# A DLRM tower: two tables gathered instead of looked up for the first halves, a gather wait dropped, lookup copies moved to ScalarE

## The edit

Tables 4 and 7 are no longer looked up in the front. Instead GpSimd gathers them, table 4 for halves 0 and 1 and table 7 for halves 0 to 2, into a part of h1, which gives five more gathers and a sixth transpose group in those halves. Their splits come last in the front, and their first lookup is the one after half 1 or 2. GpSimd's wait for a gram at the first group of each half from 2 on is taken out. After the front all lookup copies are ScalarE's, and the copies of transposes alternate by group: VectorE has the even ones, ScalarE the odd ones.

```diff
-LOOKUPS = [(ks, 0, m + 1) for m in range(WINDOW) for ks in OWN[m]]
+LOOKUPS = [(ks, 0, m + 1) for m in range(WINDOW) for ks in OWN[m] if len(ks) == 2]
...
+LATE = {ks[0]: m for m in range(WINDOW) for ks in OWN[m] if len(ks) == 1}
+SPLITS = [k for k in range(HOT) if k not in LATE] + list(LATE)
+EXTRA = [[k for k, m in LATE.items() if h <= m] for h in range(max(LATE.values()) + 1)]
+EXTRA_IDS = [(h, k) for h, ks in enumerate(EXTRA) for k in ks]
+def groups_of(h):
+    return range(NG + (h < len(EXTRA)))
+FRONT_ORDER = [("lookup", 0), ("lookup", 1), ("transpose", 0, 0), ("transpose", 0, 1), ("lookup", 2),
+               ("transpose", 0, 2), ("transpose", 0, 3), ("transpose", 0, 4), ("transpose", 0, 5), ("lookup", 3)]
...
 def on_scalar(fill):
-    return fill < FRONT_FILLS or fill % 2 == 1
+    what, _, which = FILLS[fill]
+    return fill < FRONT_FILLS or what == "lookup" or which % 2 == 1
...
+        def extra_row(h, k):
+            at = (h % 2 * len(LATE) + list(LATE).index(k)) * D
+            return h1[:, 2:4, :].rearrange("p m s -> p (m s)")[:, at:at + D]
...
-                    if h >= 2 and g == 0:
-
-                        last = (h - 1) * SETS - 1
-                        pool.wait_ge(gram_full[last % BANKS], last // BANKS + 1)
...
+                if h < len(EXTRA):
+                    if h >= 2:
+
+                        n = transpose_fill(h - 2, NG)
+                        pool.wait_ge(col_full[n % BANKS], n // BANKS + 1)
+                    for k in EXTRA[h]:
+                        at = HALVES * GATHERED + EXTRA_IDS.index((h, k))
+                        pool.indirect_dma_start(
+                            out=extra_row(h, k), out_offset=None, in_=tables[HOT_TABLES[k]],
+                            in_offset=bass.IndirectOffsetOnAxis(ap=idx[:, at:at + 1], axis=0),
+                        ).then_inc(extra_gathered[h], 16)
...
-                at, first, last = (h - m - 1) % WINDOW * HALF, OWN[m][0][0], OWN[m][-1][-1] + 1
+                ks = [k for k in sum(OWN[m], ()) if h >= len(EXTRA) or k not in EXTRA[h]]
+                at, first, last = (h - m - 1) % WINDOW * HALF, ks[0], ks[-1] + 1
...
-            make_entries(entries_to(FRONT), entries_to(FRONT) + MASKS)
+            for k in LATE:
+                make_low(k)
+            ahead = entries_to(FRONT) + MASKS
+            make_entries(entries_to(FRONT), ahead - 2)
             copy_pairs(0)
+            make_entries(ahead - 2, ahead)
             masks_behind_gram(0)
...
-                for g in range(NG):
+                for g in groups_of(h):
                     copy_transposed(h, g)
...
-                for fill in (transpose_fill(h, NG - 2), transpose_fill(h, NG - 1)):
+                for g in groups_of(h)[-3:]:
+                    fill = transpose_fill(h, g)
                     pe.wait_ge(col_copied[fill % BANKS], fill // BANKS + 1)
```

More of the change, by code:

```diff
@@ L96, in lookup_fills @@
     return [("lookup", n, k) for k in LOOKUPS[n][0]]
-FRONT_ORDER = [("lookup", 0), ("lookup", 1), ("lookup", 2), ("transpose", 0, 0), ("transpose", 0, 1), ("lookup", 3),
-               ("transpose", 0, 2), ("lookup", 4), ("transpose", 0, 3), ("transpose", 0, 4), ("lookup", 5)]
-assert FRONT == 6 and NG == 5
+LATE = {ks[0]: m for m in range(WINDOW) for ks in OWN[m] if len(ks) == 1}
[6 more added lines that the diff above has]
+               ("transpose", 0, 2), ("transpose", 0, 3), ("transpose", 0, 4), ("transpose", 0, 5), ("lookup", 3)]
+assert FRONT == 4 and NG == 5
 FILLS = []
@@ L107 @@
     if h > 0:
-        FILLS += [("transpose", h, g) for g in range(NG)]
+        FILLS += [("transpose", h, g) for g in groups_of(h)]
     if h < LAST:
@@ L150, in sem @@
             return ctx.enter_context(nc.semaphore(name))
-        idx = sb("idx", [128, HALVES, GATHERED], i32)
+        idx = sb("idx", [128, HALVES * GATHERED + len(EXTRA_IDS)], i32)
         rows = sb("rows", [128, 2, GATHERED * D], fp32)
@@ L176, in build @@
         mlp_bank = [ps(f"mlp_bank{b}", [128, 2, TILE]) for b in range(2)]
+        extra_gathered = [sem(f"extra_gathered{h}") for h in range(len(EXTRA))]
         idx_loaded = sem("idx_loaded")
@@ L211, in stage_of @@
         def stage_of(k):
-            at = (0, 8 * D, 18 * D)[k % STAGES]
+            at = SPLITS.index(k) % STAGES * 8 * D
             return pairs[:, at:at + CHUNKS[k] * D]
+        def extra_row(h, k):
+            at = (h % 2 * len(LATE) + list(LATE).index(k)) * D
+            return h1[:, 2:4, :].rearrange("p m s -> p (m s)")[:, at:at + D]
         def row_of(k, c):
@@ L227, in transposed @@
             n = transpose_fill(h, g)
+            if g == NG:
+                ks = EXTRA[h]
+                step = ks[1] - ks[0] if len(ks) == 2 else 1
+                return eT[:, :, ks[0]:ks[-1] + 1:step], \
+                    col_bank[n % BANKS][:, 0:len(ks) * HALF].rearrange("p (f s) -> p s f", s=HALF)
             return eT[:, :, HOT + GROUPS[g][0]:HOT + GROUPS[g][0] + GROUPS[g][1]], \
@@ L291, in _ @@
                             out=rows_of(h, g)[:, i * D:(i + 1) * D], out_offset=None, in_=tables[GATHERED_TABLES[f]],
-                            in_offset=bass.IndirectOffsetOnAxis(ap=idx[:, h, f:f + 1], axis=0),
+                            in_offset=bass.IndirectOffsetOnAxis(ap=idx[:, h * GATHERED + f:h * GATHERED + f + 1], axis=0),
                         ).then_inc(gathered[(h * NG + g) % RING], 16)
+                if h < len(EXTRA):
[8 more added lines that the diff above has]
+                        ).then_inc(extra_gathered[h], 16)
             for b in range(BANKS):
@@ L304, in load_table @@
                 for a, b in ((0, SPLIT), (SPLIT, ROWS)):
-                    sp.dma_start(stage_of(k)[a:b, :], src[a:b, :]).then_inc(table_loaded[k % STAGES], 16)
+                    sp.dma_start(stage_of(k)[a:b, :], src[a:b, :]).then_inc(table_loaded[SPLITS.index(k) % STAGES], 16)
             def load_hot_ids(n):
@@ L336, in store_y @@
                 sp.dma_start(out, src).then_inc(y_stored, 16)
-            sp.dma_start(idx[:, :, :].rearrange("p h f -> p (h f)"), idx_d).then_inc(idx_loaded, 16)
-            load_table(0)
+            sp.dma_start(idx[:, :], idx_d).then_inc(idx_loaded, 16)
+            load_table(SPLITS[0])
             load_hot_ids(0)
             sp.dma_start(rowid[:, :], rowid_d).then_inc(rowid_loaded, 16)
-            load_table(1)
-            load_table(2)
+            load_table(SPLITS[1])
+            load_table(SPLITS[2])
             load_hot_ids(1)
             sp.dma_start(ident[:, :], ident_d).then_inc(ident_loaded, 16)
[L346 to L350, removed]
+            for i in range(STAGES, HOT):
+                sp.wait_ge(low_made, i - 1 if i == HOT - 1 else i - STAGES + 1)
+                load_table(SPLITS[i])
+                if i in (4, 6):
+                    load_hot_ids(i // 2)
             load_hot_ids(FRONT)
@@ L379, in make_high @@
             def make_high(k):
-                act.wait_ge(table_loaded[k % STAGES], 32 * (k // STAGES) + 32)
+                i = SPLITS.index(k)
+                act.wait_ge(table_loaded[i % STAGES], 32 * (i // STAGES) + 32)
                 nc.scalar.activation(parts[k][0:ROWS, 0, :], stage_of(k)[0:ROWS, :], ACT.Copy).then_inc(high_made, 1)
@@ L458, in copy_y @@
                 nc.scalar.activation(y[:, at // Y_STRIPS:(at + size) // Y_STRIPS], layer3_out(u), ACT.Copy).then_inc(y_made, 1)
-            for k in (0, 1, 2):
+            for k in SPLITS[0:3]:
                 make_high(k)
             copy_lookup(0)
-            for k in (3, 4):
+            for k in SPLITS[3:6]:
                 make_high(k)
             copy_lookup(1)
-            make_high(5)
-            copy_lookup(2)
             copy_transposed(0, 0)
             copy_transposed(0, 1)
-            for k in (6, 7):
+            for k in SPLITS[6:8]:
                 make_high(k)
[L472 to L478, removed]
+            copy_lookup(2)
+            for g in (2, 3, 4, 5):
+                copy_transposed(0, g)
+            for k in LATE:
+                make_high(k)
             for m in range(WINDOW):
@@ L591, in make_low @@
             def make_low(k):
-                dve.wait_ge(high_made, k + 1)
+                dve.wait_ge(high_made, SPLITS.index(k) + 1)
                 nc.vector.tensor_tensor(parts[k][0:ROWS, 1, :], stage_of(k)[0:ROWS, :],
@@ L640, in look_up @@
                     fill_free(lookup_fill(n, k))
-                    if n < FRONT:
-                        pe.wait_ge(low_made, k + 1)
+                    if n < FRONT or k in LATE and n == AFTER[LATE[k]][1]:
+                        pe.wait_ge(low_made, SPLITS.index(k) + 1)
                 for c in range(chunks):
@@ L662, in transpose @@
                 fill = transpose_fill(h, g)
-                pe.wait_ge(gathered[(h * NG + g) % RING], gathered_count(h, g))
+                if g == NG:
+                    pe.wait_ge(extra_gathered[h], 16 * len(EXTRA[h]))
```

(16 more changed lines are left out.)

## What the kernel has to compute

```python
e = stack([tbl_f[ids[:, f]] for f in range(27)], axis=1)      # (2048, 27, 128)
z = einsum('bfd,bgd->bfg', e, e).reshape(B, 27 * 27)[:, TRIL_IDX]
z = concatenate([bottom_mlp_out, z], axis=1)
h = concatenate([z, bottom_mlp_out], axis=1)                  # (2048, 607)
h = maximum(h @ W_top1 + b_top1, 0)                           # 512
h = maximum(h @ W_top2 + b_top2, 0)                           # 256
y = h @ W_top3                                                # (2048, 1)
```

## Where the time went without the edit

| | before |
|---|---|
| median of 3 runs | 418.97 us (418.08 to 420.58) |
| the profiled execution | 417.24 us, its span 415.4 us |
| TensorE (PE) busy | 360.4 us, 87% |
| GpSimd (POOL) busy | 289.3 us, 70% |
| VectorE (DVE) busy | 237.9 us, 57% |
| ScalarE (ACT) busy | 157.4 us, 38% |

### Profiler output for the unedited kernel

How to read it: one execution, slowest core, us unless ns; L and a number is a source line. 1 busy time by engine, 2 the same in 40 slices (tenths; PEclk the granted TensorE clock), 3 DMA queues, 4 the chain that set the end, 5 groups by cost and what they waited for, 6 DMA issues and landing times.

```text
span 415.4 us, 9250 instructions
## 1 busy us (share of the span) xinstructions
PE 360.4 (87%) x3704; PEld 309.7 (75%) x3704; DVE 237.9 (57%) x448; ACT 157.4 (38%) x338; POOL 289.3 (70%) x279
## 2 busy tenths in 40 slices
PE   0676879797999899979999699979999899959986
PEld 0675758686888788858887488867888697849886
DVE  1586888684865573774838254681865471826120
ACT  2223434512525253524135153512525253525342
POOL 5777704777777777777777777777777777777310
PEclk9998999999999999999999699996999999969999
DMA  8968491333432423342332323242332322322110
GB/s 200 237 157 225 131 238 55 82 115 77 117 112 59 121 62 80 85 106 54 126 103 66 113 61 82 57 133 54 121 96 59 93 69 69 83 74 66 39 22 0
DMA packets 20866, 40.50 MB, mean 97 GB/s; under 512 B 7080, under 2 KB 11636, under 8 KB 20824
## 3 DMA queue, kind: packets, MB, share of 16 engines
q1 hardware_dynamic: 11962, 21.96, 18.8%
q0 software_dynamic: 8800, 17.89, 17.0%
q10 hardware_dynamic: 62, 0.06, 0.1%
HBM read 36.80 MB, written 0.01 MB: 89 GB/s over the span
## 4 chain that ended last, share of the span: by engine, by line
PE 46%; POOL 21%; issue 9%; DVE 9%; DVEq 6%; ACT 5%; DMA 3%; SPq 1%; ACTq 0%
POOL rows L290 21%; PE col_bank L652 20%; PE gram_bank L683 9%; DVEq L559 6%; PE mlp_bank L706 6%; DVE mask L552 4%; PE mlp_bank L738 4%; DVE mask L556 3%; PE col_bank L666 3%; PE mlp_bank L702 2%; DMA rows<-in_tbl,idx 2%; DMA pairs<-in_tbl 2%; DVE eH L569 1%; ACT eT L403 1%; ACT eT L398 1%
## 5 line engine op out<-in xcount | busy, mean ns | idle before, releaser
L290 POOL DMA_INDIRECT rows<-in_tbl,idx x272 | 287.5, 1057 | 100.8 <-issue 81.1
L652 PE MATMUL col_bank<-mask,parts 125*128 125x512 f32 (+3 forms) x808 | 173.6, 374 | 22.7 <-DVE mask L552 22.0
L652 PEld LDWEIGHTS col_bank<-mask,parts 125*128 125x128 f32 x808 | 143.2, 200 | 47.5 <-DVE parts L593 15.7
L552 DVE TENSOR_SCALAR mask<-hot_i,rowid 125x1024 fp32r<-125x1024 int32 (+3 forms) x152 | 103.4, 680 | 20.8 <-PE col_bank L652 10.5
L587 DVE COPY pairs<-gram_bank 26x208 f32<-26x208 f32 x128 | 46.7, 365 | 79.0 <-PE gram_bank L683 64.5
L433 ACT ACTIVATE pairs<-gram_bank 26x208 f32<-26x208 f32 x128 | 44.7, 349 | 72.7 <-PE gram_bank L683 59.7
L403 ACT ACTIVATE eT<-eH 128x256 f32<-128x256 f32 (+1 forms) x64 | 44.5, 807 | 56.9 <-DVE eH L569 56.8
L666 PE MATMUL col_bank<-ident,rows 128*128 128x128 f32 x272 | 39.8, 284 | 25.3 <-DVE eH L569 12.4
L683 PEld LDWEIGHTS gram_bank<-eT 128*58 128x58 f32 x2048 | 56.0, 133 | 7.4 <-issue 6.6
L683 PE MATMUL gram_bank<-eT 128*58 128x52 f32 x2048 | 58.0, 217 | 2.2 <-ACT eT L403 1.6
L666 PEld LDWEIGHTS col_bank<-ident,rows 128*128 128x128 f32 x272 | 31.3, 145 | 33.1 <-issue 23.8
(11 more groups left out here) (31 smaller groups left out, 70.4 us busy)
## 6 DMA issues: line engine op xcount, KB each, us to landing
hot_i<-in_hot_ids SPq DMA_DIRECT2D x13, 512.0 KB, 3.9
rows<-in_tbl,idx POOLq DMA_INDIRECT x272
pairs<-in_tbl SPq DMA_DIRECT2D x8, 448.0 KB
hot_i<-in_hot_ids SPq DMA_DIRECT2D x8, 256.0 KB, 3.5
pairs<-in_tbl SPq DMA_DIRECT2D x2, 560.0 KB
bottom<-in_bottom SPq DMA_DIRECT2D x8, 128.0 KB
hot_i<-in_hot_ids SPq DMA_DIRECT2D x2, 384.0 KB, 3.6
x<-pairs SPq DMA_DIRECT2D x16, 39.0 KB
```

The costliest lines, as they stand in the source:

```text
L290: pool.indirect_dma_start(out=rows_of(h, g)[:, i * D:(i + 1) * D], out_offset=None, in_=tables[GATHERED_TABLES[f]], in_offset=bass.Indirec ...
L552: last = nc.vector.tensor_scalar(mask[0:ROWS, entry % MASKS, 0:2 * size], ids, row_of(ks[0], c), None, ALU.is_equal)
L652: last = nc.tensor.matmul(col_bank[fill % BANKS][:, 0:size], parts[k][0:ROWS, part, c * D:(c + 1) * D], mask[0:ROWS, entry % MASKS, at:at ...
```

## On the chip

The kernel now needs 2.0% less time.

The changed kernel takes 410.84 us (median of 10 executions, 409.04 to 412.43) against 419.19 us for the kernel before in the same series (416.28 to 420.61). The ratio is 0.9804 with a 95% interval of 0.9777 to 0.9832: faster by 2.0%, 8.35 us. The profiled execution took 409.84 us, its span is 408.0 us, against 417.24 and 415.4 us, so the two traces are 7.4 us apart.

The account below looks back on a forecast made before the run. GpSimd's gathers were taken as the bound: 418.97 us less 9.4 us (16.2 us pause removed, 6.8 us for five added gathers) gave 409.6 us, with TensorE keeping up; predicted 409.5 us, range 404.5 to 415.5 us.

Parts of the forecast that it names:

- The sum for GpSimd: GpSimd's gathers: 16.2 us pause gone, less 6.8 us for five added gathers, so GpSimd ends 9.4 us earlier.
- the tail wouldn't change: Behind GpSimd's last gather, where the gram of the last half follows at 394.4 us: nothing changes.
- TensorE must be given a shorter front to follow: TensorE has 6.0 us of waiting for rows to give and must save some 3.4 us more, from the front.
- The removed wait and the shorter front: GpSimd's 16.2 us pause for half 0's gram goes; the front should save TensorE some 3.4 us more.
- TensorE's longest wait for masks, 12.5 us: In the front: this wait is in the kind of work that leaves, two single lookups and their masks.
- The first gram about 10 us earlier: End of the front: first gram, at 62.4 us before, expected about 10 us earlier.
- The relief of VectorE: Mask making no longer stops for lookup copies; 12.4 us of transposes' waits for them move to ScalarE, busy 38%.
- A queue on ScalarE: Copies, placement and transposes in sequence, half a microsecond per 23 copies: TensorE bound, about 423 us; slower: chance 0.08.

## Looking back

### Why the prediction was right, and which of its steps missed

The forecast was 409.5 us (404.5 to 415.5), and the kernel took 410.84 us, 8.35 us less than before.

**The main cause is that GpSimd's row of gathers no longer pauses.** Before, it gathered halves 0 and 1 until about 51 us and then stood still until the gram of half 0 was done, 16.2 us, and from there it gathered without rest to 387.8 us, with TensorE waiting for its rows, 6.0 us in all. With nothing changed but that wait taken out of the kernel before, the kernel took 410.07 us against 418.6 us. With the five added gathers left out of the changed kernel, the last gather came 5.9 us earlier and the time fell to 405.02 us, while TensorE ending its first gram 7.5 us earlier, with a stall in it removed, brought only 410.03 us. So the gathers set the changed kernel's time.

**The sum for GpSimd held nearly.** It set a pause of 16.2 us against five gathers at 1.355 us each, 6.8 us, and came to 9.4 us. The page before has for the gathers (busy us, mean ns, then idle time before them):

```profile
L290 POOL DMA_INDIRECT rows<-in_tbl,idx x272 | 287.5, 1057 | 100.8 <-issue 81.1
```

GpSimd's idle time ahead of the 272 gathers that both kernels have fell by 100.8 - 85.3 = 15.5 us and not by 16.2, mostly since each of the pause's two gaps leaves the 0.3 us of issue that every gather has. The five took 7.4 us with their issue, and the other 272 took 0.4 us more than before (287.9 against 287.5). That gives 15.5 - 7.4 - 0.4 = 7.7 us, and the last gather did start 387.8 - 380.1 = 7.7 us earlier. The last gram moved by 7.4 us, 2 us less than the forecast had it.

**That the tail wouldn't change held.** From the last gram to the end it was 21.0 us in both.

**The step that said that TensorE must be given a shorter front to follow was only partly true.** It counted 6.0 us of waits for rows as all that TensorE could give, and wanted 3.4 us more from the front. With the wait alone removed and the old front kept, TensorE's waits for rows went to zero and the profiled span fell by 5.7 us, as counted; the changed kernel's fell by 7.4 us. But the medians, 410.07 and 410.84 us, don't tell the two apart: the four executions of that kernel ran from 407.84 us at a granted clock of 0.987 to 413.0 us at 0.967, and in it TensorE is the bound, with no gather in the chain that ended last. Why its clock varied so much stays open.

**The removed wait and the shorter front were taken as two steps of one sum, and they are two ways to the same gain.** The forecast gave all 16.2 us to the deleted wait. In the changed kernel that wait, put back, pauses GpSimd for only 1.9 us, and the time is 412.88 us: in the changed kernel the gram that it waits for ends at 58.6 us, and GpSimd has finished its first 38 gathers at 56.8 us. With only the tables moved, and wait and copies as before, the kernel took 412.41 us. Either part alone brings most of the 8.35 us: 418.6 - 410.07 = 8.5 us the deleted wait and 418.6 - 412.41 = 6.2 us the moved tables, or 5.7 and 5.1 of 7.4 us by the profiled spans.

**The reading that TensorE's longest wait for masks, 12.5 us, belongs to the two single lookups was wrong.** It is TensorE's wait from the start of the kernel to its first product, which is of a pair of tables (start us, length us, what, in the chain that ended last before):

```profile
12.54 7.07 PE col_bank L652 x32
```

That wait is still 12.4 us in the changed kernel. TensorE's waits for masks fell from 22.0 to 15.4 us by two shorter ones, of 3.6 and 2.9 us, ahead of the pairs that followed the single lookups. The products of the two single lookups, 1.36 + 2.24 + 4.64 = 8.2 us in the timeline before, gave most of the rest of the shorter front.

**"The first gram about 10 us earlier" was mis-sized, at both ends.** It starts 14.9 us earlier (47.5 against 62.4) but ends 7.5 us earlier (58.6 against 66.0), because TensorE stands still for 5.0 us until the weights have landed and ScalarE can empty the banks. It cost next to nothing: with that stall removed the gram ended another 7.5 us earlier and the time was 410.03 us, with TensorE's waits for rows up from 16.7 to 20.7 us.

**The relief of VectorE was real, and worth nothing in time.** TensorE's waits for VectorE's lookup copies, 12.4 us before, are gone, against 4.4 us of new waits for its copies of transposes. A queue on ScalarE, which the forecast named as the way to a slower kernel, didn't form: TensorE's waits for ScalarE's copies of transposes, 6.5 us before, are gone too, and none for its lookup copies came. With the copies shared between the two engines again, the kernel took 410.52 us. What TensorE saves there it spends waiting for rows. What the moved copies would give to the kernel with the wait deleted and the old front, where TensorE is the bound, was not run.

### What to carry to other kernels

Look for the engine that never waits between two points, though its busy share be only 70%: GpSimd's 1.06 us gathers with 0.30 us of issue between them left no room, and with its one pause deleted, and nothing done for TensorE at 87% busy, the kernel took 410.07 us against 418.6 us. Then look again, as the bound can pass to the other engine: here that kernel no longer waited for a gather. When a change both removes a wait and hurries what was waited for, don't add the two; ask what the wait would still cost in the new order. A saving on the other engine is real only if its waits for the bounding one don't grow by as much.

### What the runs showed of the hardware

A gather doesn't have one price. The timelines of GpSimd and of VectorE in the changed kernel, in the same 20 us:

```profile
188.53 1.46 POOL L308 DMA_INDIRECT rows<-in_tbl,idx  x1 [0.31 <-issue]
190.29 1.32 POOL L308 DMA_INDIRECT rows<-in_tbl,idx  x1 [0.30 <-issue]
...
197.32 1.39 POOL L308 DMA_INDIRECT rows<-in_tbl,idx  x1 [0.30 <-issue]
199.01 1.40 POOL L308 DMA_INDIRECT rows<-in_tbl,idx  x1 [0.30 <-issue]
...
203.21 0.95 POOL L308 DMA_INDIRECT rows<-in_tbl,idx  x1 [0.30 <-issue]
204.46 0.94 POOL L308 DMA_INDIRECT rows<-in_tbl,idx  x1 [0.30 <-issue]
```

```profile
188.27 1.60 DVE L580 TENSOR_SCALAR mask<-hot_i,rowid 125x1024 fp32r<-125x1024 int32 x2 [0.45 <-PE col_bank L684]
190.03 0.75 DVE L580 TENSOR_SCALAR mask<-hot_i,rowid 125x1024 fp32r<-125x1024 int32 x1 [0.16 <-PE col_bank L684]
...
196.14 4.15 DVE L580 TENSOR_SCALAR mask<-hot_i,rowid 125x1024 fp32r<-125x1024 int32 x5 [0.16 <-issue]
203.01 1.37 DVE L605 COPY eT<-col_bank 128x512 f32<-128x512 f32 x2 [2.72 <-PE col_bank L703]
```

Here a gather takes 1.32 to 1.46 us beside VectorE's wide masks (1024 elements) and 0.94 to 0.95 us beside its copies out of col_bank. Over the whole timeline the 49 gathers that ran almost wholly beside wide masks have a median of 1.40 us (0.94 to 1.59), the 18 beside the 512-element masks of single tables one of 1.10 us, the 56 beside copies out of PSUM took 0.94 to 0.95 us, and the 76 with VectorE idle have a median of 0.94 us. The mean of 1.058 us against 0.94 us is (1.058 - 0.94) x 272 = 32 us over the kernel; by an estimate from the timelines some 27 us of it lie on gathers beside masks. No run here took the masks away, so the link rests on these timelines. The Trainium skill has a rule that bears on it in "SBUF — State Buffer", section "Who interferes with whom": a tensor_scalar of VectorE can enter a mode that holds the port pair that it shares with GpSimd, which is then blocked, while an instruction with at most one input in SBUF and outside such a mode doesn't contend. With that the trace agrees for the wide masks and for the copies out of PSUM. Beside the front's masks of 256 and 512 elements, also tensor_scalar, the 14 gathers have a median of 0.94 us (up to 1.11), so here a mask alone isn't enough.

TensorE's granted clock was low behind its stalls. The windows of the changed kernel and of the one without the stall (us, PE busy, granted clock, DMA share, GB/s):

```profile
47.00:52.00 5.00, 4.25 (x96) 0.66 1.10 245
52.00:57.00 5.00, 0.28 (x6) 0.83 0.59 169
57.00:62.00 5.00, 5.00 (x40) 0.50 0.25 65
62.00:67.00 5.00, 5.00 (x23) 0.99 0.26 69
```

```profile
52.00:57.00 5.00, 5.00 (x23) 1.00 0.59 169
57.00:62.00 5.00, 2.90 (x18) 1.00 0.46 110
62.00:67.00 5.00, 3.06 (x48) 0.80 0.24 62
```

After standing still for 5.0 us TensorE worked at 0.50, the lower level of 1.2 GHz, and the 32 lookup products behind the gram took 9.25 us; without the stall the same 32 took 7.57 us at 1.00. The clock had already been down once ahead of the stall (0.66 from 47 to 52 us), with 4.25 us for the gram's first 96 products against 2.77 us. But in the four other kernels that have the stall (6.2 to 7.4 us) those 96 took 2.77 us too, and the 32 products behind the stall still took 8.5 to 9.1 us. Without the stall the clock fell later, when TensorE had waited 3.4 us for a copy of transposes. So a stall off the bounding chain lengthens the work behind it too, here by 1.7 us, while TensorE had 16.7 us of waits for rows to make it up from.
